# Six steps of a delta-rule loop in one block with named waits, and the last chunk's state product left out

## The chip, the cores and the metric

The kernel runs on one core of one Trainium2 chip. The metric is the device time of one execution in microseconds (us): the median of three runs, and beside it one profiled execution whose trace the rows below come from. PE is the engine for matrix products (PEld its weight load), DVE the vector engine, ACT the one for activation functions, POOL a second, slower vector engine, and SP the engine that here only issues DMA transfers. Each engine runs its own list of instructions in order and waits for another through semaphores, that is counters that one instruction raises and another waits on.

## The reference

Two layers, each a mixer and a feed-forward part with layer norms, on x of 2 x 1024 tokens by 256 features. The change touches the mixer of the second layer, a gated delta rule with 16 key heads of width 128 and two value heads for each. Cut to what matters:

```python
mixed = silu(causal_conv4(hidden @ W_qkv)); q, k, v = split(mixed)
z, beta, g = hidden @ W_z, sigmoid(hidden @ W_b), -exp(A_log) * softplus(hidden @ W_a + dt_bias)
q, k = l2norm(q) * 128 ** -0.5, l2norm(k)
# per head and chunk: decay = exp(gj[i] - gj[j]) below the diagonal, gj = cumsum(g)
attn = inverse(I + strictly_lower(beta * k @ k.T * decay))
v_corr, k_cd = attn @ (v * beta), attn @ (k * beta * exp(gj))
def chunk_step(st, j):                       # st: the state, 128 x 128
    v_new = v_corr[j] - k_cd[j] @ st
    out_c = exp(gj) * q[j] @ st + tril(q[j] @ k[j].T * decay) @ v_new
    st = st * exp(gj_last) + (k[j] * exp(gj_last - gj)).T @ v_new
    return st, out_c                         # only the outputs are used, not the last state
y = norm_w * rms_norm(out * silu(z));  result = y @ W_out
```

## The kernel before

All activations stay in SBUF. The mixer in question is `delta`; its work is cut into **slots**, one for each head h and batch half b. A half has 1024 tokens, that is NC = 8 chunks c of 128. The function `slot` writes the code of one slot for each of the five engines, and a slot is a piece of a software pipeline, with four parts that belong to different heads:

- **scan**: the recurrence over the 8 chunks of this slot's head. For chunk c, PE makes keys times state (L1139), DVE the correction `d_rest` (L1416), PE the new values (L1159, with `d_TT`, the inverse), ACT copies them out twice (`d_Und` with a decay as scale, L1285, and `d_Un`), PE adds `d_K`.T times `d_Und` to the state (the state product, L1175) and finishes the output (L1178), DVE updates the state (L1432) and gates the output (L1440). PE's product for the gate z of chunk c + 1 follows (L1097).
- **follow**: makes ready the next slot's head. ACT takes silu of its key and query (L1260), PE the sums of their squares (the norms, L1110) and the grams key x key and key x query (L1104), DVE weighs the grams with scales and decays `d_G` into `d_E` and `d_PT` (L1376). SP writes the 32x32 diagonal blocks of `d_E` to DRAM and reads them back as `d_blk` with one block in a partition row; POOL inverts them all in 62 steps that depend on one another (L1052, L1056); SP writes the result to DRAM and reads it back as `d_TTc` and `d_TT` (L976). DVE transposes (L1490), and PE, ACT and DVE put the 128x128 inverse together from 32x32 and 64x64 products (L1219 to L1253).
- **conv**: projects the head after that and applies the four taps: four pieces a stream (key, two values, query) on PE (L1088) into one wide pair of banks, then ACT and DVE (L1367) for the taps. It also loads the decays `d_G`, which ACT turns into exponentials (L1350) at the end of the slot.
- **past**: normalises and projects the second half of the output of the slot before. The normalisation needs a mean of squares (ACT squares, L1267; DVE reduces, L1391, and makes a first guess of the inverse root, L1386) and Newton steps on POOL (L1009), then POOL scales (L1024). The first half of a slot's own output is treated so inside the slot, from chunk 4 on.

The order on an engine is the order of the code: for each chunk c the parts stand one after another, as written out by hand. Two spare PSUM banks go round by a list of names (`names`, `take`). Each slot is a `stage` of its own: an `nc.Block` with its own semaphores, all counting from zero, and at its end a barrier of all engines that also clears them (L66). `delta` runs two slots ahead of the loop, a loop of 15 rounds with two slots each, and three slots behind it, so 35 blocks. In the names below, `o` is the other half (the one that is prepared) and `b` the one that is scanned.

```python
        nc.all_engine_barrier(sems_to_clear=range(min(ids), max(ids) + 1))     # L66, the end of stage
        step(0, -1, conv=True)
        step(1, -1, follow=True, conv=True, load_w=True)
        with nc.Fori(0, HEADS - 1, hint_back_edge=True) as h:
            step(0, h, scan=True, follow=True, conv=True, past=True, load_wo=True)
            step(1, h, scan=True, follow=True, conv=True, past=True, load_w=True)
```

## Time and profile before

| | |
|---|---|
| median of three runs | 3731.39 us (3729.07 to 3738.69) |
| profiled execution | 3726.74 us |
| its span in the trace | 3724.7 us |
| mean granted clock of PE | 0.887 |
| busy share: PE, PEld, DVE, ACT, POOL | 80%, 56%, 52%, 36%, 38% |
| DMA while the loop runs (800 to 3390 us) | 133.65 MB, 52 GB/s |

The span is what the trace covers from the first to the last instruction; the execution's own time lies 2.0 us above it. A row of a timeline gives the start, the duration, the engine (a q behind it is its issuing queue), the line of the kernel, the operation with output and inputs, how many instructions the row stands for, and in brackets how long the engine had been idle and what ended that. A granted clock of 1.00 is 2.4 GHz and 0.50 is 1.2 GHz.

### The profile page before, as it was taken

The page shows a single profiled execution, that of the slowest core. Times are in us where ns is not written, and L with a number is a line of the kernel's source. Part 1 is how long each engine was busy: PE and PEld are TensorE (multiplying, and loading weights), DVE is VectorE, ACT ScalarE, POOL GpSimd, SP SyncE. Part 2 cuts the span into 40 slices and gives each one's busy share as a digit, 9 for nine tenths or more (in the row PEclk, how much of TensorE's full clock was granted, in tenths as well). Part 3 has the DMA queues.
Part 4 walks back from the last instruction along what each step waited for, and adds up shares of the span by engine and source line. Part 5 has one row for each costly group of instructions (what it writes and reads, how often), then busy time and mean ns, then how long its engine had stood idle before and what let it go on. Part 6 is the DMA issues. An engine that isn't in the chain of part 4 may idle for free. (4 is left out here: it accounts for less than half of the span.)

```text
span 3724.7 us, 52734 instructions
## 1 busy us (share of the span) xinstructions
PE 2984.3 (80%) x18654; PEld 2088.3 (56%) x18654; DVE 1945.2 (52%) x3978; ACT 1345.6 (36%) x2601; POOL 1404.2 (38%) x3211
## 2 busy tenths in 40 slices
PE   6778565688888888888888888888888888887687
PEld 3444442566666666666666666666666666666333
DVE  5454543455555555555555555555555555553323
ACT  4332322333333344434443333433433334433211
POOL 0110212444444444444444444544454444443100
PEclk8778776799999999999999999999999999998889
DMA  1110002222232232322332233222233222221000
GB/s 42 40 30 10 24 14 37 51 46 57 47 59 48 58 53 46 52 46 51 50 61 46 53 53 52 46 52 49 57 51 60 48 50 52 46 52 35 1 24 23
DMA packets 377392, 164.50 MB, mean 44 GB/s; under 512 B 278016, under 2 KB 360832, under 8 KB 376704
## 3 DMA queue, kind: packets, MB, share of 16 engines
q1 hardware_dynamic: 377216, 161.80, 23.4%
q8 instruction: 154, 2.52, 0.3%
q14 instruction: 22, 0.18, 0.0%
HBM read 134.75 MB, written 19.66 MB: 41 GB/s over the span
## 5 line engine op out<-in xcount | busy, mean ns | idle before, releaser
L1088 PE MATMUL psum<-x,d_w 128*128 128x512 f32 x1024 | 507.2, 626 | 112.9 <-DVE d_cv L1367 51.8
L1285 ACT ACTIVATE d_Und<-psum,d_sc 128x128 f32<-128x128 f32 x512 | 159.9, 363 | 799.8 <-PE psum L1159 799.5
L1052 POOL TENSOR_TENSOR d_prod<-d_inv,d_blk 128x126 f32<-128x126 f32 (+22 forms) x992 | 349.5, 352 | 119.0 <-DMA d_blk<-blocks 43.7
L1056 POOL TENSOR_TENSOR d_inv<-d_inv,d_prod 128x126 f32<-128x126 f32 (+22 forms) x992 | 364.2, 367 | 77.8
L1097 PE MATMUL psum<-d_wz,x 128*128 128x256 f32 x1024 | 306.9, 428 | 90.6 <-PEq L66 90.6
L1088 PEld LDWEIGHTS psum<-x,d_w 128*128 128x128 f32 x1024 | 187.8, 198 | 294.3 <-issue 164.8
L1432 DVE SCALAR_TENSOR_TENSOR d_S<-d_S,d_mine,psum 128x128 f32<-128x128 f32 x384 | 116.1, 344 | 397.1 <-PE psum L1175 397.1
L1159 PE MATMUL psum<-d_rest,d_TT 128*128 128x128 f32 x896 | 180.1, 331 | 175.3 <-DVE d_rest L1416 172.3
L997 POOL COPY d_taps<-d_taps_all 128x16 f32 (+1 forms) x32 | 6.3, 196 | 785.8 <-issue 394.2
L1159 PEld LDWEIGHTS psum<-d_rest,d_TT 128*128 128x128 f32 x896 | 139.3, 219 | 272.9 <-DVE d_rest L1416 258.4
L1274 ACT ACTIVATE d_z<-psum 128x256 f32<-128x256 f32 x256 | 97.8, 382 | 504.2 <-PE psum L1097 504.2
L1097 PEld LDWEIGHTS psum<-d_wz,x 128*128 128x128 f32 x1024 | 197.5, 214 | 113.4 <-issue 94.4
L1128 PE MATMUL psum<-d_yq,d_wo 128*128 128x512 f32 x520 | 249.4, 614 | 9.1 <-DVE d_TT L1497 8.3
L1367 DVE SCALAR_TENSOR_TENSOR d_cv<-psum,d_taps,d_cv 128x1023 f32<-128x1023 f32 (+2 forms) x192 | 244.9, 1276 | 20.3 <-ACT d_cv L1316 17.9
L1416 DVE SCALAR_TENSOR_TENSOR d_rest<-psum,d_mine,d_V 128x128 f32<-128x128 f32 x448 | 135.7, 344 | 156.7 <-PE psum L1139 156.7
L1175 PE MATMUL psum<-d_Und,d_K 128*128 128x256 f32 x512 | 199.7, 477 | 21.0 <-ACT d_Und L1285 20.9
L1009 POOL TENSOR_TENSOR d_spare<-d_roots 128x24 f32<-128x24 f32 x102 | 22.9, 225 | 497.9 <-DVE d_roots L1386 492.6
L1178 PEld LDWEIGHTS psum<-d_Un,d_PT 128*128 128x128 f32 x1024 | 182.9, 223 | 21.3
L1178 PE MATMUL psum<-d_Un,d_PT 128*128 128x128 f32 x1024 | 179.2, 304 | 0.0
L1440 DVE SCALAR_TENSOR_TENSOR d_y<-psum,d_iq,d_z 128x256 f32<-128x256 f32 x256 | 122.9, 480 | 95.6 <-PE psum L1175 84.1
L1165 PE MATMUL psum<-d_S,d_qe 128*128 128x128 f32 x896 | 162.2, 312 | 0.0
L1128 PEld LDWEIGHTS psum<-d_yq,d_wo 128*128 128x128 f32 x520 | 95.3, 193 | 118.8 <-issue 81.0
(290 smaller groups left out, 6182.7 us busy)
## 6 DMA issues: line engine op xcount, KB each, us to landing
d_G<-rows SPq DMA_DIRECT2D x32, 1024.0 KB, 13.8
d_qe<-rows SPq DMA_DIRECT2D x32, 1024.0 KB, 12.3
d_blk<-blocks SPq DMA_DIRECT2D x64, 256.0 KB, 3.8
d_w<-in_w_heads SPq DMA_DIRECT2D x17, 512.0 KB, 3.5
d_inv<-seed SPq DMA_DIRECT2D x32, 256.0 KB, 12.5
blocks<-d_E SPq DMA_DIRECT2D x128, 64.0 KB, 2.1
solved<-d_inv SPq DMA_DIRECT2D x64, 128.0 KB, 2.9
d_TTc<-solved SPq DMA_DIRECT2D x128, 64.0 KB, 2.3
```

Source lines behind the costliest of these rows:

```text
L1052: pool.tensor_tensor(prod, T[:, 0:m, j:j + 1].to_broadcast([P, m, w]), mid(A[:, j, j + 1:], m), ALU.mult).then_inc(solve_step, 1)
L1056: pool.tensor_tensor(T[:, 0:m, j + 1:], T[:, 0:m, j + 1:], prod, ALU.add).then_inc(solve_step, 1)
L1088: mm = pe.matmul(wide[:, j * W:(j + 1) * W], t.w[:, kt, w * P:(w + 1) * P], x[:, kt, b * L + j * W:b * L + (j + 1) * W], start=kt == 0, st ...
L1097: mm = pe.matmul(pair(out), x[:, kt, b * L + c * C:b * L + (c + 1) * C], t.wz[:, kt, :], start=kt == 0, stop=kt == KT - 1)
L1128: mm = pe.matmul(out[:, :], t.wo[:, r, i * P:(i + 1) * P], t.yT[:, r, :], start=r == 0, stop=r == R - 1)
L1159: mm = pe.matmul(banks[3][:, r * P:(r + 1) * P], TT(b)[:, c * R + r, :], rest[:, r * P:(r + 1) * P], start=True, stop=True)
L1165: pe.matmul(banks[4][:, r * P:(r + 1) * P], qe(b)[:, c, r, :], t.S[:, r, :], start=r == 0, stop=False)
L1175: pe.matmul(pair(banks[2]), K(b)[:, c, :], t.Und[:, p, :], start=True, stop=True).then_inc(state_add, 1)
L1178: mm = pe.matmul(banks[4][:, r * P:(r + 1) * P], PT(b)[:, c, r, :], t.Un[:, p, r * P:(r + 1) * P], start=c == 0 and r == 0, stop=r == R - 1)
L1285: ins = act.activation(t.Und[:, p, r * P:(r + 1) * P], banks[3][:, r * P:(r + 1) * P], ACT.Copy, scale=sc(b)[:, 2, c, r:r + 1])
L1367: dve.scalar_tensor_tensor(out=out[:, j:], in0=wide[:, 0:L - j], scalar=t.taps[:, s, TAPS - 1 - j:TAPS - j], in1=out[:, j:], op0=ALU.mult, ...
L1416: ins = dve.scalar_tensor_tensor(out=t.rest[:, r * P:(r + 1) * P], in0=banks[2][:, r * P:(r + 1) * P], scalar=t.mine[:, b, NUPTO, c, r:r + 1],
```

## The change

`slot` becomes `steps`, which takes a list of slots and writes them into one block, and the loop runs 5 rounds of six slots (three heads) where it ran 15 rounds of two. The two slots ahead share a block, the three behind share one: 7 blocks instead of 35. Inside a block nothing is cleared; a class `Step` keeps, for each semaphore, its count at the start of a slot (`z`), and every wait counts from there. Where the barrier used to separate two slots, waits are added that name what has to be over (the helper `since`, which writes none where the count is zero).

Beside that, five things change:

1. At the head of a slot PE makes the first two pieces of the key projection right after the gate, the third ahead of the norm of the keys, the fourth behind it; before, all four stood behind that norm. The norm of the keys gets a spare bank (name "nk") instead of one of the two banks of the pieces, and the semaphores `norms`, `norms_read` and `z_moved` go.
2. In the last chunk the copies `d_Und` and the state product are left out, whose result nothing read.
3. DVE's reduce and guess for the first half of the output move from chunk 4 to chunk 5, behind that chunk's taps.
4. POOL copies the tables of a slot when the scan, the taps and the exponentials of the slot before are done; ACT's exponentials raise `G_ready` for it. SP issues the loads of `d_qe` and of the seed once the last output of the slot before is made.
5. PE waits for the loads of weights where it first uses them.

```diff
+class Step:
+    def __init__(self, before, b, h, scan=False, follow=False, ...):
+        base = before.uses if before else 0
+        self.at = {n: base + i for i, n in enumerate(names)}
+        self.z = before.after if before else dict.fromkeys(SEMAPHORES, 0)
...
+        self.after = {n: self.z[n] + here[n] for n in SEMAPHORES}
+def steps(nc, k, banks, t, a, x, *todo):
+    plan = []
+    for b, h, on in todo:
+        plan.append(Step(plan[-1] if plan else None, b, h, **on))
...
+    def since(eng, sem, n):
+        if n > 0:
+            eng.wait_ge(sem, n)
...
         def _(sp):
+            for it in plan:
                 if follow:
+                    since(sp, outs, z["outs"])
                     sp.dma_start(qe(o)...).then_inc(decay_in, 16)
                     sp.dma_start(t.inv[:, :], a.seed).then_inc(seed_in, 16)
...
         def _(pool):
+                if follow:
+                    since(pool, rest_ready, z["rest_ready"])
+                    pool.tensor_copy(mine(o), ...).then_inc(mine_ready, 1)
                 if conv:
+                    since(pool, tapped, z["tapped"])
+                    since(pool, G_ready, z["G_ready"])
                     pool.tensor_copy(t.taps[:, :, :], ...).then_inc(taps_ready, 1)
...
         def _(pe):
                 for c in range(NC):
+                    if c == 0:
+                        since(pe, w_in, z["w_in"])
                     if scan and c == 0:
                         gate(0)
+                    if conv and c == 0:
+                        piece(0, 0)
+                        piece(0, 1)
...
+                    if scan and c == 0:
+                        since(pe, free6, (it.before.uses + 1) // 2 if before else 0)
+                        since(pe, free7, it.before.uses // 2 if before else 0)
                     if scan:
-                        if c: pe.wait_ge(news_moved, c)
+                        since(pe, news_moved, z["news_moved"] + c)
...
                     if follow and c == 0:
+                        since(pe, PT_ready, z["PT_ready"])
                         pe.wait_ge(silu_done, z["silu_done"] + 1)
                         gram(0, key(o))
...
-                    if scan:
+                    if scan and c < NC - 1:
                         pe.wait_ge(decayed, z["decayed"] + c + 1)
                         pe.matmul(pair(banks[2]), K(b)[:, c, :], t.Und[:, p, :], ...).then_inc(state_add, 1)
...
+                    if conv and c == 0:
+                        piece(0, 2)
                     if follow and c == 0:
+                        out = take("nk")
                         pe.wait_ge(squared, z["squared"] + 1)
-                        norm(banks[0], t.E...).then_inc(norms, 1)
+                        norm(out, t.E...).then_inc(spare_ready, 1)
                     if conv and c == 0:
-                        for i in range(4):
-                            piece(0, i)
+                        piece(0, 3)
...
         def _(act):
                     if follow and c == 0:
+                        since(act, keys_seen, z["keys_seen"])
+                        since(act, tapped, z["tapped"] - 3)
                         silu(0, key(o), t.ck[:, :])
...
+                    if c == 0:
+                        since(act, spare_ready, before.uses if before else 0)
                     if follow and c == 0:
                         act.activation(t.E..., key(o), ACT.Square).then_inc(squared, 1)
...
         def _(dve):
                     if follow and c == 0:
...
+                        since(dve, G_ready, z["G_ready"])
                         weigh(0, 1, t.E, E_ready)
...
-                    if scan and c == 4:
+                    if scan and c == 5:
                         rms(first + 1, t.var[:, :])
...
-        with nc.Fori(0, HEADS - 1, hint_back_edge=True) as h:
-            step(0, h, scan=True, follow=True, conv=True, past=True, load_wo=True)
-            step(1, h, scan=True, follow=True, conv=True, past=True, load_w=True)
+        with nc.Fori(0, (HEADS - 1) // BODY, hint_back_edge=True) as n:
+            run(*((b, n * BODY + i, dict(load_wo=True, **all_on) if b == 0 else dict(load_w=True, **all_on))
+                  for i in range(BODY) for b in range(B)))
```

What the change moves is seen best in the engines' lists. The first place is PE at the boundary of two slots of the loop. `d_TT`, `d_blk` are the last 64x64 products of the assembly, `d_wz`, `x` the gate, `x`, `d_w` the pieces, `d_V`, `d_TT` the first new values, `d_key` the grams, `ones`, `d_E` and `ones`, `d_blk` the norms of keys and queries. Before:

```order
L1253 MATMUL psum<-d_TT,d_blk 64x64 x16
L63 UNCONDITIONAL_BRANCH
L1068 UNCONDITIONAL_BRANCH
L1097 MATMUL psum<-d_wz,x 128x256 x2
L1159 MATMUL psum<-d_V,d_TT 128x128 x2
L1104 MATMUL psum<-d_key 128x128 x4
L1175 MATMUL psum<-d_Und,d_K 128x256
L1178 MATMUL psum<-d_Un,d_PT 128x128 x2
L1097 MATMUL psum<-d_wz,x 128x256 x2
L1110 MATMUL psum<-ones,d_E 128x1 x8
L1088 MATMUL psum<-x,d_w 128x512 x4
L1110 MATMUL psum<-ones,d_blk 128x1 x8
```

And the same place in the changed kernel, between two slots of one block:

```order
L1326 MATMUL psum<-d_TT,d_blk 64x64 x16
L1155 MATMUL psum<-d_wz,x 128x256 x2
L1146 MATMUL psum<-x,d_w 128x512 x2
L1225 MATMUL psum<-d_V,d_TT 128x128 x2
L1162 MATMUL psum<-d_key 128x128 x4
L1242 MATMUL psum<-d_Und,d_K 128x256
L1248 MATMUL psum<-d_Un,d_PT 128x128 x2
L1155 MATMUL psum<-d_wz,x 128x256 x2
L1146 MATMUL psum<-x,d_w 128x512
L1168 MATMUL psum<-ones,d_E 128x1 x8
L1146 MATMUL psum<-x,d_w 128x512
L1168 MATMUL psum<-ones,d_blk 128x1 x8
```

The branches of the block's end are gone, two pieces stand ahead of the first new values, one ahead of the norm of the keys, and one is left between the two norms.

The second place is DVE from chunk 4 to chunk 6. `d_S` is the state, `d_y` the gated output, `d_ss`, `d_var`, `d_rstd` the reduce and guess, `d_rest` the correction, `d_cv` the taps. Before:

```order
L1440 SCALAR_TENSOR_TENSOR d_y<-psum,d_iq,d_z 128x256
L1391 TENSOR_REDUCE d_ss<-d_yq 128x8
L1393 TENSOR_SCALAR d_var<-d_ss 128x8
L1386 TENSOR_SCALAR d_rstd<-d_var 128x8
L1416 SCALAR_TENSOR_TENSOR d_rest<-psum,d_mine,d_V 128x128 x2
L1367 SCALAR_TENSOR_TENSOR d_cv<-psum,d_taps,d_cv 128x1023
L1432 SCALAR_TENSOR_TENSOR d_S<-d_S,d_mine,psum 128x128 x2
L1440 SCALAR_TENSOR_TENSOR d_y<-psum,d_iq,d_z 128x256
L1367 SCALAR_TENSOR_TENSOR d_cv<-psum,d_taps,d_cv 128x1022
L1367 SCALAR_TENSOR_TENSOR d_cv<-psum,d_taps,d_cv 128x1021
L1416 SCALAR_TENSOR_TENSOR d_rest<-psum,d_mine,d_V 128x128 x2
```

The same stretch in the changed kernel:

```order
L1535 SCALAR_TENSOR_TENSOR d_y<-psum,d_iq,d_z 128x256
L1510 SCALAR_TENSOR_TENSOR d_rest<-psum,d_mine,d_V 128x128 x2
L1461 SCALAR_TENSOR_TENSOR d_cv<-psum,d_taps,d_cv 128x1023
L1527 SCALAR_TENSOR_TENSOR d_S<-d_S,d_mine,psum 128x128 x2
L1535 SCALAR_TENSOR_TENSOR d_y<-psum,d_iq,d_z 128x256
L1461 SCALAR_TENSOR_TENSOR d_cv<-psum,d_taps,d_cv 128x1022
L1461 SCALAR_TENSOR_TENSOR d_cv<-psum,d_taps,d_cv 128x1021
L1485 TENSOR_REDUCE d_ss<-d_yq 128x8
L1487 TENSOR_SCALAR d_var<-d_ss 128x8
L1480 TENSOR_SCALAR d_rstd<-d_var 128x8
L1510 SCALAR_TENSOR_TENSOR d_rest<-psum,d_mine,d_V 128x128 x2
```

The three instructions of reduce and guess stood ahead of the correction of chunk 5 and now stand ahead of that of chunk 6.

The third place is PE in the last chunk, from the first 32x32 products (`d_Tc`, `d_E`) to the second kind (`d_prod`, `d_TTc`). Before:

```order
L1219 MATMUL psum<-d_Tc,d_E 32x32 x32
L1139 MATMUL psum<-d_S,d_key 128x256
L1159 MATMUL psum<-d_rest,d_TT 128x128 x2
L1165 MATMUL psum<-d_S,d_qe 128x128 x2
L1175 MATMUL psum<-d_Und,d_K 128x256
L1178 MATMUL psum<-d_Un,d_PT 128x128 x2
L1229 MATMUL psum<-d_prod,d_TTc 32x32
```

In the changed kernel:

```order
L1291 MATMUL psum<-d_Tc,d_E 32x32 x32
L1202 MATMUL psum<-d_S,d_key 128x256
L1225 MATMUL psum<-d_rest,d_TT 128x128 x2
L1231 MATMUL psum<-d_S,d_qe 128x128 x2
L1248 MATMUL psum<-d_Un,d_PT 128x128 x2
L1301 MATMUL psum<-d_prod,d_TTc 32x32
```

The state product (`d_Und`, `d_K`) is gone; the rest stands as it stood.

## Rows read from the trace of the kernel before

**Rows 1.** POOL's timeline, the first copies: start us, us, engine, line, operation, idle before

```profile
707.41 0.25 POOL L1002 COPY d_mine<-d_tab 128x80 f32 x1
...
3357.29 0.25 POOL L1002 COPY d_mine<-d_tab 128x80 f32<-128x80 f32 x1 [26.33 <-issue]
```

**Rows 2.** PE's timeline through one slot of the loop, with its neighbours' edges

```profile
1498.97 2.05 PE L1253 MATMUL psum<-d_TT,d_blk 64*64 64x64 f32 x32
1503.30 1.10 PE L1097 MATMUL psum<-d_wz,x 128*128 128x256 f32 x4 [2.28 <-PEq L66]
...
1505.66 2.08 PE L1104 MATMUL psum<-d_key 128*128 128x128 f32 x8 [0.71 <-ACT d_key L1260]
...
1513.29 3.70 PE L1088 MATMUL psum<-x,d_w 128*128 128x512 f32 x8 [0.26 <-DVE d_sums L1448]
...
1557.35 1.22 PE L1159 MATMUL psum<-d_rest,d_TT 128*128 128x128 f32 x4 [4.01 <-DVE d_rest L1416]
...
1572.84 2.11 PE L1219 MATMUL psum<-d_Tc,d_E 32*32 32x32 f32 x64 [0.93 <-ACT d_yq L1267]
...
1578.21 1.22 PE L1175 MATMUL psum<-d_Und,d_K 128*128 128x256 f32 x2
...
1588.19 2.04 PE L1253 MATMUL psum<-d_TT,d_blk 64*64 64x64 f32 x32
...
1593.71 0.79 PE L1097 MATMUL psum<-d_wz,x 128*128 128x256 f32 x1 [3.48 <-PEq L66]
```

**Rows 3.** DVE's timeline in the same slot

```profile
1513.07 0.17 DVE L1448 TENSOR_SCALAR d_sums<-psum 128x8 f32<-128x8 f32 x1 [3.10 <-PE psum L1110]
...
1518.70 0.17 DVE L1463 TENSOR_SCALAR d_sums<-psum 128x8 f32<-128x8 f32 x1 [1.33 <-PE psum L1110]
...
1520.14 2.16 DVE L1376 SCALAR_TENSOR_TENSOR d_E<-psum,d_sc,d_G 128x128 f32<-128x128 f32 x8 [0.28 <-PE psum L1104]
...
1555.14 1.22 DVE L1391 TENSOR_REDUCE d_ss<-d_yq 128x8 f32<-128x1024 f32 x1 [3.64 <-ACT d_yq L1263]
...
1561.80 2.59 DVE L1367 SCALAR_TENSOR_TENSOR d_cv<-psum,d_taps,d_cv 128x1022 f32<-128x1022 f32 x2
...
1570.43 2.12 DVE L1490 STREAM_TRANSPOSE d_Tc<-d_TTc 32x512 f32<-32x512 f32 x3
```

**Rows 4.** The issuing queue of SP in the same slot, its last four loads

```profile
1563.79 2.08 SPq L976 DMA_DIRECT2D d_TT<-solved  x4
```

**Rows 5.** DMA issues of the run: transfer, queue, count, KB each, median us to landing

```profile
d_TT<-solved SPq DMA_DIRECT2D x128, 64.0 KB, 2.4
```

**Rows 6.** Groups by line, the transposes: count | busy us, mean ns | idle before, releaser

```profile
L1490 DVE STREAM_TRANSPOSE d_Tc<-d_TTc 32x512 f32<-32x512 f32 x96 | 67.1, 698 | 26.0 <-DMA d_TT<-solved 25.2
```

**Rows 7.** Who waits for whom, PE at block boundaries: us, times, longest

```profile
PE psum L1097 <- PEq L66: 90.6, 32, 3.6
```

**Rows 8.** ACT's timeline at the boundary

```profile
1499.79 2.44 ACT L1350 ACTIVATE d_G<-d_G,d_ngc 128x128 f32<-128x128 f32 x8
1503.25 1.28 ACT L1260 ACT_TABLE_LOAD   x1 [1.02 <-PEq L66]
1504.55 1.06 ACT L1260 ACTIVATE d_key<-d_ck 128x1024 f32<-128x1024 f32 x1
```

**Rows 9.** Busy time by engine in three stretches; behind POOL: granted clock, DMA share, GB/s

```profile
1505.70:1511.20 5.50, 5.50 (x20) 4.96 (x21) 0.91 (x2) 5.01 (x9) 0.00 (x0) 0.50 0.94 79
1557.35:1561.20 3.85, 3.85 (x15) 3.52 (x16) 1.74 (x3) 0.90 (x3) 2.79 (x15) 0.50 0.71 116
1572.84:1582.04 9.20, 8.49 (x176) 7.56 (x176) 2.28 (x4) 6.17 (x15) 0.00 (x0) 0.81 0.06 18
```

**Rows 10.** POOL's timeline, the first Newton step and the scaling of one half

```profile
1557.75 0.20 POOL L1009 TENSOR_TENSOR d_spare<-d_rstd 128x8 f32<-128x8 f32 x1
...
1561.15 1.90 POOL L1024 TENSOR_TENSOR d_y<-d_y,d_rstd 128x1024 f32<-128x1024 f32 x1
```

**Rows 11.** DMA queues from 800 to 3390 us: packets, MB, share of 16 engines

```profile
q8 instruction: 133, 2.18, 0.3%
```

More of the change, by code:

```diff
@@ L1070, in _ @@
             count = 0
-            def take(name):
-                nonlocal count
-                assert at[name] == count, (name, names, count)
-                if count >= 2:
-                    pe.wait_ge(free[count % 2], count // 2)
-                count += 1
-                return spare(name)
-            def piece(s, i):
-                j, kt = divmod(i, KT)
-                w = wcols[CONV[s]]
-                if i == 0 and s:
-                    pe.wait_ge(tapped, s)
-                if i == 0 and s == 0 and follow:
-                    pe.wait_ge(norms_read, 1)
-                mm = pe.matmul(wide[:, j * W:(j + 1) * W], t.w[:, kt, w * P:(w + 1) * P],
-                               x[:, kt, b * L + j * W:b * L + (j + 1) * W], start=kt == 0, stop=kt == KT - 1)
-                if i == 3:
-                    mm.then_inc(product, 1)
@@ L1093, in gate @@
-            def gate(c):
-                out = take(f"z{c}")
-                for kt in range(KT):
-                    mm = pe.matmul(pair(out), x[:, kt, b * L + c * C:b * L + (c + 1) * C], t.wz[:, kt, :],
-                                   start=kt == 0, stop=kt == KT - 1)
-                mm.then_inc(spare_ready, 1)
-            def gram(half, rhs):
-                for c in range(4 * half, 4 * half + 4):
-                    mm = pe.matmul(cut(banks[5], c % 4), cut(key(o), c), cut(rhs, c), start=True, stop=True)
-                mm.then_inc(grams, 1)
@@ L1107, in norm @@
-            def norm(out, s):
-                for c in range(NC):
-                    mm = pe.matmul(out[:, c:c + 1], cut(s, c), k.ones[:, 0:1], start=True, stop=True)
-                return mm
-            def turn(name, parts):
-                out = take(name)
-                for i, m in enumerate(parts):
-                    mm = pe.transpose(cut(out, i), m, k.ident[:, :])
-                mm.then_inc(spare_ready, 1)
-            def turn_y(name, half, i):
-                turn(name, [t.y[:, half, 2 * i + c, r * P:(r + 1) * P] for r in range(R) for c in range(2)])
```

1103 lines of the change are left out of this document (596 added, 507 removed).

## The prediction

> **What bounds the kernel now.** I read the chip's page first, then one slot of the loop as a timeline of each engine, then who waits for whom. A slot is one (head, batch half) step of the loop; the page gives 30 of them to 15 rounds. POOL's first copies show how long they are: from the first loop slot at 707.41 to the slot behind the loop at 3357.29 there are 30 slots [rows 1], 2649.9 us, or 88.3 each. So 71% of the span is this loop, and the sum is made on it. I follow one slot, from the last 64x64 product of the slot before it, which ends at 1498.97 + 2.05 = 1501.02, to its own last one, at 1588.19 + 2.04 = 1590.23 [rows 2]: 89.2. The reader is to see five stretches in it that follow one another:
>
> (a) 21.3: to the last masked gram (d_E), which ends at 1520.14 + 2.16 = 1522.30 [rows 3];
> (b) 45.4: d_E goes out, POOL solves the 32x32 blocks, and the result comes back. The last four loads (d_TT) are issued from 1563.79 to 1565.87 [rows 4] and need 2.4 to land [rows 5], so they are in at about 1567.7;
> (c) 2.7: nobody waits for them; DVE gets to the transposes that read them at 1570.43 [rows 3];
> (d) 2.4: transposes, 2.12, and the step to PE's first 32x32 product at 1572.84 [rows 2, 3];
> (e) 17.4: from there to the end of the slot.
>
> In (a) PE, ACT and DVE work at the head of the slot, in (e) PE is nearly always busy; (b) runs beside the state scan of PE, DVE and ACT, and today the scan is the later one, by (c). Over the whole run the transposes waited only 25.2 us for d_TT, in 32 slots [rows 6]. This is the point of the forecast: whatever the scan wins beyond (c) is lost to (b).
>
> **The change part by part.**
>
> *Barriers.* At a boundary inside a round PE idles 2.28, at the jump back 3.48 [rows 2]; all 32 such waits sum to 90.6 [rows 7]. Of the 30 boundaries ahead of loop slots 25 go, and 5 stay (one ahead of each six). Where one goes, PE has its next gate and two convolution pieces queued, and they wait for nothing that is late: the bank is free when DVE has copied the first 64x64 half, and the taps of the slot before are done. So the 2.28 are filled. The next wait is for ACT: its exponentials end at 1499.79 + 2.44 = 1502.23, and the table load and silu that now come 1.02 later take 1.28 + 1.06, so the key is there at 1504.6 instead of 1505.6 [rows 8]. PE comes to it at 1501.0 + 0.9 (gate) + 1.8 (two of the four pieces that took 3.70 [rows 2]) + 0.5 = 1504.2, and waits 0.4 where it waited 0.71 [rows 2].
>
> *The clock.* After the boundary and that wait the granted clock was 0.50, its lower level (1.2 GHz), for the 5.5 us from 1505.70, with PE busy in all of them [rows 9]. With PE busy through the boundary I expect the upper level there: 5.5 at half speed are 2.75 lost. If it drops all the same, they stay in the sum.
>
> *Pieces moved.* Three pieces (2.77) now stand ahead of the norm of the keys, one (0.92) between it and the norm of the queries. DVE got the first norm at 1513.07, 12.0 after the end of the slot before, and the second after a wait of 1.33 [rows 3]. New: 12.0 - 2.3 - 0.3 - 2.75 + 2.8 = 9.5 for the first; from it to the last d_E row 1522.30 - 1513.07 = 9.2 less the 1.33 and some 0.3 of smaller waits, 7.6, since the second norm is then early. So (a) = 17.1.
>
> *(b)* has the same 62 dependent POOL steps and the same DMAs: 45.4. The d_qe load and the seed now start as soon as the last chunk's output is made, so they end before POOL wants them; they cannot shorten (b).
>
> *The variance of the output (reduce, guess) moves from DVE's chunk 4 to chunk 5.* Today DVE waits in chunk 4 for ACT's squares until 1555.14 [rows 3] and the correction of chunk 5 stands behind: PE idles 4.01 [rows 2], and its next 3.85 busy microseconds run at clock 0.50 [rows 9]. Behind the move PE waits only for the correction itself (0.6 plus hand-overs, 0.9): -3.1, and -1.9 if the clock holds. The reduce now stands behind two taps (2.59 from 1561.80 [rows 3]), and the correction of chunk 6 behind it, 1.6 later; but at that place PE has two pieces to do that wait for the same taps (1.8), so that only 0.3 shows. POOL starts its Newton steps later: from 1557.75 to the end of the normalisation at 1561.15 + 1.90 it needed 5.3 [rows 10]. Counted from the new end of the reduce, 56.0 into the slot, that ends at 61.3; PE wants it at 60.6. This 0.7 is hidden by (b): the transposes cannot begin before 17.1 + 45.4 = 62.5. Without that cover it would cost 0.7.
>
> *What is late next.* DVE came to the transposes 69.4 into the slot; less 4.2 from (a), 3.1, 1.9, plus 0.3, it comes at 60.5. The loads land at 62.5. So (c) is 0 and DVE waits about 2 us; behind DVE's wait stands only chunk 7, which PE starts after the same product anyway. Of the 9 us that the scan wins, (b) takes 2 back.
>
> *The last chunk's state product.* PE's two passes at 1578.21 show 1.22 [rows 2]. ACT loses two copies, mostly hidden behind PE's d_qe product. The first 9.2 us of (e) ran at a mean clock of 0.81 [rows 9], and there the 32x32 products stay; so of the 1.22, between none of it (if PE then waits for ACT's next copy instead) and all, I take -0.9: (e) = 16.5.
>
> Sum of a slot inside a round: 17.1 + 45.4 + 0 + 2.4 + 16.5 = 81.4, against 88.3: 6.9, times 25 = 172. A first slot of six keeps the barrier; its key norm comes 2.77 later and DVE's 1.6 of waits go, so (a) is about 21.4 and the slot 85.7: 2.6 times 5 = 13. Around the loop three more boundaries go, at 90.6/32 = 2.8 each, and two state products: 10. The jump back over a body three times as long I price at 4 in all (0 to 5 x 3.48 [rows 2]). Together 172 + 13 + 10 - 4 = 191. The profiled execution took 3726.7; that gives 3536, and as the median of the runs is 4.7 above it, 3540.
>
> **A rule that speaks against the change.** In the loop one instruction queue alone moved anything, 133 packets in 2590 us [rows 11]. So one engine's code is brought again in every slot, and the others' stays. The Trainium skill, "Runtime: NRT & Kernel Launch", section "Instruction fetch mechanics", says that most engines hold 512 instructions and TensorE 2048, that they are refilled in order, mostly hidden, and that a taken branch out of that window stalls for a fetch. By it DVE, ACT and POOL, whose loop bodies triple, would begin to fetch, and stall at the jump; the trace agrees that today they don't fetch, and no run here shows the stall. By its hidden refill the sum stays at 3540.
>
> **The rivals.**
>
> *Tail and head at full clock (3490).* If PE, kept busy, holds the upper level in (e) too, its 8.49 busy microseconds at 0.81 [rows 9] shrink by 1.6: 79.8 a slot, 40 us less in 25 slots; with the rest a little better, 3490. Against it: the 32x32 products and the waits around them stay, and DVE's wait for the loads adds idle time just ahead of them.
>
> *The head keeps its price (3610).* If the clock falls at the slot's start all the same, (a) is 19.9, a slot 84.2, and the gain 4.1 x 25 + 13 + 10 - 4 = 122: 3610. For it: the 64x64 products just ahead of the boundary are small ones; against it: nothing but the gap lay between them and the slow stretch [rows 2, 9].
>
> *The slots don't overlap (3645).* If one of the new named waits is as strict as the barrier, all 30 slots are like the first of six: 2.6 x 30 + 10 = 88. I find none: each names work that is done before the engine gets there, except ACT's exponentials.
>
> *Slower: the code is fetched on the path (3750).* Should DVE, ACT and POOL stop for each packet as PE stops at a jump (3.48), with two such stops a slot in (a) or (e), where their work is on the path, 30 x 7 = 210 is lost: 3750. It decides from 191 / 30 = 6.4 a slot on. Against it: PE's own 133 packets, 4.5 a slot, leave no wait of PE inside a slot that isn't some engine's.
>
> **How the numbers follow.** Chances: the forecast 0.62, full clock 0.12, head keeps its price 0.16, no overlap 0.06, fetch on the path 0.04. The range, 3485 to 3620, reaches to the two neighbours (3490 and 3610) and leaves out the last two rivals, 0.10, and what lies beyond; the unknown sizes, (b) one microsecond either way (25 us) and the last chunk's product none or all (9 us less or 27 more), lie inside it. About 0.3% is what a measurement of this kernel can tell from no change. Faster by more than that holds in all cases but the last: 0.95; within 0.3% 0.01; slower 0.04.
>
> **What would show it.** In the new profile: the POOL copies of slots of one round some 81 apart, with one of 85 to 86 in six; no PE idle of 2.28 between a 64x64 product and the next gate inside a round; granted clock 1.0 over the first 15 us of such a slot; the first d_E group 17 us after the last 64x64 product; PE's 4.01 in chunk 5 below 1; DVE waiting for d_TT in most slots, some 50 us in all instead of 25.2; PE's share of the span up by 4 points. The forecast is wrong if the transposes still don't wait (then the scan is still the bound, and some wait in it was missed), if the head of the slot still shows clock 0.50, or if ACT, DVE or POOL show waits that no semaphore ended.

## The result: faster, by a little over half of what was forecast

The changed kernel takes 3628.1 us (median of four runs, 3614.3 to 3636.7); the kernel before takes 3730.2 beside it. The ratio is 0.9719, with a 95% interval of 0.9681 to 0.9757: 102 us gained, where 191 were forecast, and the time lies above the range. The profiled execution took 3614.3, its span 3612.3.

First the changed kernel's groups by line (count | busy us, mean ns | idle before, releaser). They answer to the waits of the kernel before at the boundary, in chunk 5 and at the transposes [rows 2, 6, 7].

```profile
L1155 PE MATMUL psum<-d_wz,x 128*128 128x256 f32 x1024 | 273.8, 391 | 16.9 <-PEq L66 16.9
L1225 PE MATMUL psum<-d_rest,d_TT 128*128 128x128 f32 x896 | 178.4, 330 | 96.3 <-DVE d_rest L1510 96.2
L1586 DVE STREAM_TRANSPOSE d_Tc<-d_TTc 32x512 f32<-32x512 f32 x96 | 67.3, 701 | 67.7 <-DMA d_TT<-solved 66.8
L1291 PE MATMUL psum<-d_Tc,d_E 32*32 32x32 f32 x2048 | 81.5, 207 | 82.4 <-DVE d_Tc L1586 80.5 <-ACT d_yq L1347 1.9
```

The waits that the change was to take away are gone or halved: PE's at barriers fell from 90.6 to 16.9 us, its waits for the correction to 96.3 (175.3 on the page of before). DVE's transposes now wait 66.8 us for the loads of the inverse instead of 25.2, as the forecast says they must. In the kernel before all of the 25.2 lay in the slot just ahead of the loop and the one just behind it; now 28 of the 30 loop slots wait as well, 39.5 us in all. The last row is the one that the forecast had no term for: PE stands idle 82.4 us ahead of the first 32x32 products (L1291; 48.6 in the kernel before), and some 62 of them (28 before) lie in the 30 loop slots.

One slot inside a round, PE's timeline (start us, us, engine, line, operation, idle before):

```profile
1039.16 2.05 PE L1326 MATMUL psum<-d_TT,d_blk 64*64 64x64 f32 x32
1041.14 1.13 PE L1155 MATMUL psum<-d_wz,x 128*128 128x256 f32 x4
1042.11 1.88 PE L1146 MATMUL psum<-x,d_w 128*128 128x512 f32 x4
1043.82 0.61 PE L1225 MATMUL psum<-d_V,d_TT 128*128 128x128 f32 x4
1044.94 1.13 PE L1162 MATMUL psum<-d_key 128*128 128x128 f32 x8 [0.51 <-ACT d_key L1340]
...
1090.72 0.68 PE L1225 MATMUL psum<-d_rest,d_TT 128*128 128x128 f32 x4 [0.80 <-DVE d_rest L1510]
...
1096.58 1.98 PE L1146 MATMUL psum<-x,d_w 128*128 128x512 f32 x4 [1.86 <-DVE d_cv L1461]
1098.72 0.68 PE L1225 MATMUL psum<-d_rest,d_TT 128*128 128x128 f32 x4 [0.17 <-DVE d_rest L1510]
...
1107.20 3.40 PE L1291 MATMUL psum<-d_Tc,d_E 32*32 32x32 f32 x64 [2.60 <-DVE d_Tc L1586]
```

and DVE's at three places of it, which answer to [rows 3]:

```profile
1050.39 0.17 DVE L1543 TENSOR_SCALAR d_sums<-psum 128x8 f32<-128x8 f32 x1 [2.86 <-PE psum L1168]
...
1056.55 2.16 DVE L1470 SCALAR_TENSOR_TENSOR d_E<-psum,d_sc,d_G 128x128 f32<-128x128 f32 x8 [1.03 <-PE psum L1162]
...
1104.92 2.13 DVE L1586 STREAM_TRANSPOSE d_Tc<-d_TTc 32x512 f32<-32x512 f32 x3 [1.88 <-DMA d_TT<-solved]
```

The gate follows the last 64x64 products without a gap, where PE idled 2.28 [rows 2]; the 4.01 of chunk 5 are 0.80 (the two rows behind it are chunk 6). But the 32x32 products, which took 2.11 [rows 2], take 3.40 here, behind an idle time of 2.60. Busy time by engine in this slot, in three stretches (up to the last d_E; from there to the 32x32 products; the tail behind; then the granted clock, DMA share and GB/s):

```profile
1041.20:1058.70 17.50, 16.99 (x87) 14.23 (x87) 8.70 (x31) 12.70 (x22) 3.13 (x14) 0.81 0.01 4
1058.70:1107.20 48.50, 40.43 (x199) 27.49 (x198) 31.81 (x70) 14.12 (x31) 37.32 (x83) 0.99 0.30 60
1107.20:1128.80 21.60, 20.80 (x247) 15.98 (x247) 8.87 (x12) 7.71 (x19) 1.12 (x2) 0.62 0.23 51
```

In the tail PE is busy for 20.80 of 21.60 us at a mean clock of 0.62. Its first 16.5 us ran at the lower level throughout, the rest at the upper one:

```profile
1107.20:1123.70 16.50, 15.71 (x180) 11.89 (x181) 6.31 (x9) 5.29 (x12) 1.12 (x2) 0.50 0.18 38
1123.70:1128.80 5.10, 5.10 (x68) 4.09 (x66) 2.56 (x3) 2.42 (x7) 0.00 (x0) 1.00 0.39 91
```

Other slots fare better. The same three stretches of a later slot:

```profile
1391.30:1407.70 16.40, 14.54 (x87) 11.54 (x87) 8.59 (x31) 12.74 (x22) 2.18 (x11) 1.00 0.01 1
1407.70:1455.15 47.45, 40.17 (x197) 27.23 (x197) 31.81 (x70) 14.13 (x31) 37.14 (x86) 1.00 0.32 61
1455.15:1471.80 16.65, 15.56 (x247) 12.23 (x247) 8.77 (x12) 7.73 (x19) 2.18 (x2) 0.90 0.42 44
```

The same code takes 80.5 us here and 87.6 there, and 4.95 of the 7.1 lie in the tail.

The following table is worked out from the traces over the 30 loop slots of each kernel: the way to the last d_E, which is (a) of the prediction; from there to the first 32x32 product, which is (b) to (d); the tail (e); PE's idle time just ahead of the 32x32 products (with fillers there, ahead of the fillers and behind them); and the mean clock in the tail. In the last row chunk 7 has moved out of (e) into (b-d). PE's idle time inside the tail is 0.9 to 1.1 us in every row. The runs of the second half are told below; the ratio is to the kernel before on the same chip.

| kernel | (a) | (b-d) | (e) | slot | idle ahead | clock in (e) | median us | ratio (interval) |
|---|---|---|---|---|---|---|---|---|
| before | 20.1 | 50.5 | 17.7 | 88.3 | 0.92 | 0.88 | 3731 | 1 |
| changed | 17.8 | 48.2 | 18.9 | 85.0 | 2.08 | 0.75 | 3628 | 0.972 (0.968 to 0.976) |
| five fillers | 18.0 | 52.0 | 16.2 | 86.1 | 0.88 | 0.95 | 3645 | 0.976 (0.973 to 0.979) |
| two fillers | 17.7 | 49.3 | 15.9 | 82.9 | 0.98 | 0.97 | 3560 | 0.953 (0.950 to 0.955) |
| two fillers behind | 17.6 | 48.3 | 19.1 | 84.9 | 1.83 | 0.90 | 3634 | 0.974 (0.971 to 0.976) |
| reduce in chunk 4 | 17.7 | 50.8 | 17.8 | 86.3 | 0.92 | 0.83 | 3657 | 0.979 (0.976 to 0.982) |
| before, reduce in chunk 5 | 20.6 | 48.2 | 20.1 | 88.9 | 1.94 | 0.74 | 3748 | 1.002 (0.999 to 1.005) |
| before, two fillers | 19.6 | 52.3 | 16.7 | 88.7 | 0.93 | 0.95 | 3740 | 1.002 (1.000 to 1.004) |
| chunk 7 ahead, loads later | 18.1 | 49.4 | 15.0 | 82.5 | 0.27 | 0.86 | 3535 | 0.946 (0.944 to 0.948) |

### The profile page after: what moved, and what is told of

Its sections match the earlier page's. It is cut to its first block and busy times, and to the rows that moved or that the text cites. A ratio compares the mean times of both kernels' runs of the same rounds, so it can differ in the third digit from the quotient of the medians.

```text
span 3612.3 us, 51979 instructions
## 1 busy us (share of the span) xinstructions
PE 2985.1 (83%) x18582; PEld 2078.7 (58%) x18590; DVE 1939.9 (54%) x3978; ACT 1323.0 (37%) x2537; POOL 1412.8 (39%) x3211
## 5 line engine op out<-in xcount | busy, mean ns | idle before, releaser
L1146 PE MATMUL psum<-x,d_w 128*128 128x512 f32 x1024 | 528.5, 638 | 115.0 <-DVE d_cv L1461 74.6
L1366 ACT ACTIVATE d_Und<-psum,d_sc 128x128 f32<-128x128 f32 x448 | 140.9, 368 | 715.2 <-PE psum L1225 714.5
L1155 PE MATMUL psum<-d_wz,x 128*128 128x256 f32 x1024 | 273.8, 391 | 16.9 <-PEq L66 16.9
L1186 PE MATMUL psum<-d_yq,d_wo 128*128 128x512 f32 x520 | 282.4, 689 | 4.1 <-DVE d_TT L1593 3.3
L1225 PE MATMUL psum<-d_rest,d_TT 128*128 128x128 f32 x896 | 178.4, 330 | 96.3 <-DVE d_rest L1510 96.2
L1461 DVE SCALAR_TENSOR_TENSOR d_cv<-psum,d_taps,d_cv 128x1023 f32<-128x1023 f32 (+2 forms) x192 | 245.0, 1276 | 20.6 <-ACT d_cv L1402 18.2
L1155 PEld LDWEIGHTS psum<-d_wz,x 128*128 128x128 f32 x1024 | 178.9, 195 | 33.7 <-issue 17.8
L1186 PEld LDWEIGHTS psum<-d_yq,d_wo 128*128 128x128 f32 x520 | 111.5, 223 | 131.0 <-issue 103.4
L1248 PEld LDWEIGHTS psum<-d_Un,d_PT 128*128 128x128 f32 x1024 | 167.4, 210 | 12.9 <-ACT d_Un L1370 0.2
L1242 PE MATMUL psum<-d_Und,d_K 128*128 128x256 f32 x448 | 149.9, 417 | 28.7 <-ACT d_Und L1366 28.7
L1248 PE MATMUL psum<-d_Un,d_PT 128*128 128x128 f32 x1024 | 171.0, 294 | 0.0
## 6 DMA issues: line engine op xcount, KB each, us to landing
d_G<-rows SPq DMA_DIRECT2D x32, 1024.0 KB, 13.9
```

The costliest lines, as they stand in the source:

```text
L1146: mm = pe.matmul(wide[:, j * W:(j + 1) * W], t.w[:, kt, w * P:(w + 1) * P], x[:, kt, b * L + j * W:b * L + (j + 1) * W], start=kt == 0, st ...
L1155: mm = pe.matmul(pair(out), x[:, kt, b * L + c * C:b * L + (c + 1) * C], t.wz[:, kt, :], start=kt == 0, stop=kt == KT - 1)
L1186: mm = pe.matmul(out[:, :], t.wo[:, r, i * P:(i + 1) * P], t.yT[:, r, :], start=r == 0, stop=r == R - 1)
L1225: mm = pe.matmul(banks[3][:, r * P:(r + 1) * P], TT(b)[:, c * R + r, :], rest[:, r * P:(r + 1) * P], start=True, stop=True)
L1242: pe.matmul(pair(banks[2]), K(b)[:, c, :], t.Und[:, p, :], start=True, stop=True).then_inc(state_add, 1)
L1248: mm = pe.matmul(banks[4][:, r * P:(r + 1) * P], PT(b)[:, c, r, :], t.Un[:, p, r * P:(r + 1) * P], start=c == 0 and r == 0, stop=r == R - 1)
```

## The experiments

**Is it the clock?** After the result the theory was: the tail is long because PE is idle ahead of it and the granted clock falls. Its rivals were hand-overs between the engines in the tail, and code that is fetched. The first run fills the idle time with products that nobody reads, called fillers here.

```diff
                         out = take("x32")
+                        for _ in range(5):
+                            pe.matmul(out[:, :], k.ident[:, :], x[:, 0, 0:W], start=True, stop=True)
                         pe.wait_ge(turned, z["turned"] + 1)
```

> The changed kernel with five additional products of 128x512 on PE (some 0.47 us each at the upper clock level, 2.35 in all) ahead of the wait for the transposes, written into the bank that the 32x32 products overwrite next. Nothing else is touched. Theory 1 (clock): the tail of a slot is 18.9 us instead of the 16.5 of the forecast because PE is idle for 2.1 us ahead of the 32x32 products and the granted clock then falls; with that time filled the tail's clock rises from 0.75 to 0.88 or more, the tail is 16.5 to 17.3, and the time falls by 50 to 70, to 3560 to 3580. Theory 2 (hand-overs): the tail is long because of waits between the engines in it, whatever the clock; the products are only additional work, and the time is 3630 to 3655. Theory 3 (code): the tail is long because engines wait for code that is fetched; the same 3630 to 3655.

Measured: 3645, ratio 0.9758. The clock in the tail rose to 0.95 and the tail fell by 2.8 us, more than expected; but the time didn't fall, and by itself it lies in the range of the two rivals. The price of a product was wrong: each of these 128x512 products shows as two instructions. PE's timeline of this run:

```profile
1542.78 4.56 PE L1288 MATMUL psum<-x,ident 128*128 128x512 f32 x10 [0.93 <-ACT d_yq L1349]
```

Five take 4.56 us, 0.91 each, and the way to the 32x32 products grew by 3.7. So the tail's length does follow the clock: the hand-overs and the code in it are as they were, and PE's idle time in it is 1.1 us against 0.9. And the filling has to be smaller than the gap. The next run has two in place of five.

```diff
+                        for _ in range(2):
+                            pe.matmul(out[:, :], k.ident[:, :], x[:, 0, 0:W], start=True, stop=True)
```

> As the run with five filling products, but with two: there the five took 4.56 us (0.91 each, not 0.47 as I had reckoned), and the way to the 32x32 products grew by 3.7 us while the tail shrank by 2.8 at a clock of 0.95. Two take 1.8 us, less than the idle time of 2.1 that they fill. Theory 1 (clock): the way to the 32x32 products grows by at most 1, the tail's clock is 0.85 to 0.95 and the tail 16.2 to 17.2: 1 to 2.5 us a slot less, 3555 to 3600. If the filling has to be complete for the clock to hold, 3615 to 3640, with the tail's clock still near 0.75.

Measured: 3560, ratio 0.9525, inside the expectation: some 70 us faster than the changed kernel, though with additional work. In 28 of 30 slots PE's gap right ahead of the 32x32 products is at most 0.42 and the tail 15.8 on average. What stays is a wait of up to 0.93 for ACT, now ahead of the fillers; the kernel before has it too [rows 2]. One slot's tail in this run, and PE's rows at its start:

```profile
1514.70:1530.30 15.60, 14.49 (x248) 11.06 (x247) 8.77 (x12) 7.73 (x19) 0.25 (x1) 1.00 0.56 64
```

```profile
1512.80 1.98 PE L1288 MATMUL psum<-x,ident 128*128 128x512 f32 x4 [0.93 <-ACT d_yq L1349]
1514.72 2.11 PE L1293 MATMUL psum<-d_Tc,d_E 32*32 32x32 f32 x64
```

The tail's work took PE 20.80 busy microseconds at clock 0.62 in the slot shown first and takes 14.49 at 1.00 here.

**Is it the idle time, or too little large work?** The fillers do two things at once. The same two were put behind the 32x32 products, so that the gap stays.

```diff
                         mm.then_inc(spare_ready, 1)
+                    if follow and scan and c == 6:
+                        for _ in range(2):
+                            pe.matmul(banks[3][:, :], k.ident[:, :], x[:, 0, 0:W], start=True, stop=True)
```

> The changed kernel with the same two filling products (1.8 us at the upper clock level), but behind the first 32x32 products instead of ahead of the wait, so that PE stays idle for some 2 us where it did. It asks whether the clock falls because of the idle time or because the tail holds too little of PE's large products. If it is the idle time: the tail's clock stays near 0.75, the products take up to 3.6 us at the lower level, the tail is 20.5 to 22, and the time 3665 to 3720. If it is the share of large products: the clock holds at 0.9, the tail is 17.5 to 18.5, and the time 3585 to 3630.

Measured: 3634, ratio 0.9736, between the two expectations and not told apart from the changed kernel. The gap stayed (1.83), the clock in the tail rose to 0.90, and the products cost what they brought: 19.1 against 18.9. So the idle time is not the whole cause. Of the way from 0.75 to 0.97, some two thirds come with the added products even where the gap stays; the rest came with the shorter gap.

The changed kernel itself shows that the clock can fall with no idle time at all. In the head of the slot shown first it fell at 1052.0, and PE had been busy without a break for the 7 us before; in the last 3.5 of them it made the norms, products of 128x1 (L1168), with one piece between them:

```profile
1045.00:1052.00 7.00, 7.00 (x47) 5.89 (x47) 2.42 (x11) 6.97 (x12) 0.00 (x0) 1.00 0.00 0
1052.00:1058.70 6.70, 6.70 (x29) 6.27 (x30) 5.59 (x21) 1.99 (x5) 2.73 (x12) 0.50 0.00 0
```

In 22 of the 25 heads inside a round it falls so, 10.4 to 12.2 us into the slot, during the norms or just behind them. Nor does the gap tell the clock slot by slot: 0.93 us ahead of one tail of the changed kernel left it at 0.74, 3.29 ahead of another at 0.81. That the tail is long because the clock falls is shown; which of PE's work and which idle time the clock follows stays open.

**The same in the kernel before.** If the forecast missed an effect of waiting for the loads, the single edit that brings the scan there early should show it without any change of the blocks: the kernel before, with only the reduce and guess moved.

```diff
-                if scan and c == 4:
+                if scan and c == 5:
                     rms(first + 1, t.var[:, :])
```

> The kernel before, with only the reduce and guess of the output's first half moved from chunk 4 to chunk 5 on DVE. The scan comes to the transposes some 4 us earlier, of which the loads of the inverse let 2.5 through. By the working of the forecast, without a change of the tail: 2.5 x 30 = 76 less than before, 3655 to 3665. Theory 1 (clock): PE now waits for the loads ahead of the 32x32 products, the granted clock of the tail falls below the 0.88 that it has in the kernel before, and 1 to 2.4 us a slot are lost again: 3680 to 3730.

Measured: 3748, ratio 1.002 (0.9987 to 1.0054): no change, even above the range for the clock. In the trace the way from the last d_E to the 32x32 products fell by 2.3, from 50.5 to 48.2, where 2.5 were expected, and the tail grew by 2.4, from 17.7 to 20.1. One slot of this run on PE:

```profile
1491.12 3.40 PE L1219 MATMUL psum<-d_Tc,d_E 32*32 32x32 f32 x64 [2.13 <-DVE d_Tc L1490]
```

and its tail:

```profile
1491.10:1513.40 22.30, 21.57 (x248) 16.53 (x248) 8.86 (x12) 8.22 (x21) 0.23 (x1) 0.62 0.01 1
```

The gain of 2.3 us is given back in a tail whose clock falls (0.74 on average, 0.88 before), in the old kernel, with barriers and all; the head grew by 0.5 besides. Next, the two fillers in the kernel before, at the same place:

```diff
                     out = take("x32")
+                    for _ in range(2):
+                        pe.matmul(out[:, :], k.ident[:, :], x[:, 0, 0:W], start=True, stop=True)
                     pe.wait_ge(turned, 1)
```

> The kernel before with two filling products ahead of the wait for the transposes, where PE is idle for 0.92 us in each slot and the tail's clock is 0.88. The 32x32 products begin 0.9 later or less. If the idle time sets the clock there too, the tail falls from 17.7 to 16.2, 0.6 to 1.5 a slot less: 3690 to 3720. If the filling does nothing for the clock: 3735 to 3765.

Measured: 3740, ratio 1.0023: the same. The tail did fall to 16.7 at clock 0.95, but the 32x32 products began 1.84 later, not 0.9. The idle time of 0.92 wasn't filled: it is a wait for ACT, and the fillers stand behind it (27.8 us in 30 slots, 0.93 each):

```profile
L1216 PE MATMUL psum<-x,ident 128*128 128x512 f32 x128 | 64.1, 624 | 27.8 <-ACT d_yq L1269 27.8
```

So the work costs what the clock brings, and the clock rose from 0.88 to 0.95 with the same idle time ahead: again the added products alone did that.

**The other direction:** the changed kernel with the reduce back in chunk 4.

```diff
-                    if scan and c == 5:
+                    if scan and c == 4:
                         rms(first + 1, t.var[:, :])
```

> The changed kernel with the reduce and the guess of the output's first half back in chunk 4 on DVE. The wait of some 4 us in chunk 5 returns, so the scan comes to the transposes 3 to 5 us later, and they wait no more for the loads (66.8 us in all now). Theory 1 (clock): PE's idle time ahead of the 32x32 products falls back to 0.9, the tail's clock rises, and the tail gives back 1.2 to 2.4 of the 2 to 3 us that the scan loses: 3620 to 3670. Theory 2 (hand-overs): nothing is given back, 30 x 2 to 3 are lost: 3690 to 3720.

Measured: 3657, ratio 0.9794, in the range of the clock theory and far from that of the hand-overs. The scan's way is 2.5 longer, the gap is back at 0.92, and the tail gives 1.2 of it back. So this edit, which brings PE's wait of 4 us in chunk 5 down to 0.8, is worth some 30 us here and nothing in the kernel before.

**What the parts are worth.** First the state product back in the last chunk:

```diff
-                    if scan and c < NC - 1:
+                    if scan:
                         pe.wait_ge(decayed, z["decayed"] + c + 1)
...
-                    if scan and c < NC - 1:
+                    if scan:
                         for r in range(R):
                             ins = act.activation(t.Und[:, p, r * P:(r + 1) * P], banks[3][:, r * P:(r + 1) * P], ACT.Copy,
```

> The changed kernel with the last chunk's state product and its two copies on ACT put back. By the forecast it is worth 0.9 a slot, 30 times: 3655. If the copies delay ACT's next copy as well, up to 1.8 a slot: 3680. If what lies around hides it: 3628, the same.

Measured: 3648, ratio 0.9759, 15 to 20 us slower by the medians and the ratios; the intervals overlap, so neither nothing nor 27 is excluded. Then two slots a block:

```diff
-BODY = 3
+BODY = 1
```

> The changed kernel with two slots a block (15 rounds, as before) instead of six, the rest unchanged. 15 slots instead of 5 stand behind a barrier. By the traces such a slot takes 90.0 us and one inside a round 84.0, so 10 x 6 = 60 are lost: 3690. By the forecast's sizes (85.7 and 81.4) 43: 3670. Theory 3 (code): the round is a third as long, the additional 84 code packets go away, and if they cost time in the long round some of it comes back: below 3650.

Measured: 3676, ratio 0.9843: 48 us slower for ten more barriers, 4.8 each, near the forecast's sizes (43). No gain from the shorter code shows.

**A version that does without the gap.** Chunk 7 of the scan needs nothing of the inverse, yet stands behind the wait for it. The edit puts it ahead on PE, with the DVE and ACT steps that go with it (the transposes leave chunk 6 and stand behind the correction of chunk 7, ACT's copy of the 32x32 result moves to chunk 7 too):

```diff
-                    if follow and c == 6:
+                    if follow and c == 7:
                         out = take("x32")
...
+                    if scan and c == 7:
...
+                        project("o0", 0)
                     if follow and c == 7:
                         out = take("y32")
...
-                            project(f"o{i}", i)
+                        project("o1", 1)
...
                         ins.then_inc(rest_ready, 1)
...
+                    if follow and c == 7:
+                        dve.wait_ge(back_in, z["back_in"] + 16 * 2 * NB32)
...
+                            ins = dve.transpose(t.Tc[rows, :, at_col:at_col + S32], t.TTc[rows, :, :])
...
                     if conv and c % 2:
                         tap(c // 2, 1)
```

> The changed kernel with chunk 7 of the scan moved ahead of the wait for the inverse: on PE chunk 7's products stand ahead of the first 32x32 products, the two output projections stand one behind each kind of 32x32 products, DVE transposes behind chunk 7's correction, ACT copies the 32x32 result behind chunk 7's values. All the arithmetic is the same. Theory 1 (clock): PE's idle time of 2.1 us is filled with work that has to be done anyway, some 4 us of it leave the tail, and the tail's clock holds at 0.85 or more: the tail is 11.5 to 13.5 instead of 18.9, the way to it at most 1 longer, 5 us a slot less: 3450 to 3520. Theory 2 (hand-overs): what leaves the tail comes back as waits between the 32x32 products, the copies and the 64x64 products, and the tail is 15 or more: 3530 to 3620.

Measured: 3606, ratio 0.9636 (0.962 to 0.9653): faster than the changed kernel, but far from the expectation by the clock and in the range of the one by hand-overs. In 20 slots the tail was 14.0 to 17.3, where 11.5 to 13.5 were expected; in the other ten it was 21 to 23, with up to 8.8 us of idle PE in it. PE's wait in these ten and its timeline in one of them:

```profile
PE psum L1319 <- issue: 69.4, 10, 8.4
```

```profile
2139.31 0.65 PE L1319 MATMUL psum<-d_Tc,d_E 64*64 64x64 f32 x8 [0.37 <-DVE d_TT L1596]
2148.40 2.39 PE L1319 MATMUL psum<-d_Tc,d_E 64*64 64x64 f32 x21 [8.44 <-issue]
```

PE stops in the middle of a group of products and waits for nothing that a semaphore shows. DMA in this slot: SP issued the loads of d_qe (1024 KB) and of the seed at 2131.1, right behind the last output, and the DMA engines were full:

```profile
2139.80:2145.00 5.20, 0.16 (x3) 0.08 (x2) 2.47 (x3) 0.00 (x0) 0.00 (x0) 0.76 1.00 75
2145.00:2148.40 3.40, 0.00 (x1) 0.00 (x1) 0.00 (x0) 0.00 (x0) 0.00 (x0) 0.50 0.46 108
```

The DMA queues follow (packets, MB, share of 16 engines). From 2131 to 2145 only data moved:

```profile
q1 hardware_dynamic: 947, 0.97, 86.4%
```

From 2145 to 2148.4 the next packet of code comes, and PE goes on at 2148.40:

```profile
q8 instruction: 1, 0.02, 2.4%
```

It is so in all ten waits: a packet of this queue starts 2.2 to 3.0 us before PE goes on.

The next run changes one wait, so that SP issues both loads after the last 64x64 products:

```diff
                     since(sp, outs, z["outs"])
+                    since(sp, spare_ready, before.uses if before else 0)
```

> The run with chunk 7 moved ahead took 3606, not 3450 to 3520: in 10 of its slots PE stands still in the middle of the 64x64 products for up to 8.4 us with no semaphore to wait for, while all DMA engines are busy with the loads of d_qe and the seed, and a packet of PE's code moves only when these are through. Here SP issues the two loads after the last 64x64 products of the slot before (one more wait), everything else as in that run. Theory (code behind the loads): the idle time in the tail falls from 3.5 to about 1.1 us in every slot, the tail is 14 to 16.5, the slot 81 to 82: 3500 to 3530. If the stall has another cause, it stays, and the time is 3590 to 3620.

Measured: 3535 (3529 to 3543), ratio 0.9459 (0.9442 to 0.9475), at the upper end of the expectation. The wait of 69.4 us at L1319 with no releaser is gone from the list, and the tail is 13.9 to 16.4 in all 30 slots. So the early loads made PE stand still, and the packet of code behind them is what the trace shows it waiting for. It is the fastest kernel of this study: 93 us less than the changed kernel, some 200 less than before. Its clock is still full in none of its tails (0.77 to 0.94).

The same with ten slots a block:

```diff
-BODY = 3
+BODY = 5
```

> As the run before it in this list, with ten slots a block instead of six (3 rounds). Two barriers less, each worth 5 to 7 us by the difference of 48 us for ten between two and six slots a block: 8 to 14 less than its neighbour. If a longer body costs time for code, it is slower than its neighbour.

Measured: 3543, ratio 0.947: not faster than its neighbour (0.9459), the intervals overlap. The two barriers' 8 to 14 us don't show. And the later loads with the two fillers, in the changed kernel's own order:

```diff
                     since(sp, outs, z["outs"])
+                    since(sp, spare_ready, before.uses if before else 0)
...
+                        for _ in range(2):
+                            pe.matmul(out[:, :], k.ident[:, :], x[:, 0, 0:W], start=True, stop=True)
```

> The run with two filling products (3560), with the loads of d_qe and of the seed issued after the last 64x64 products of the slot before. If the early loads delay PE's code or the loads of the inverse in the changed kernel's own order too, some of the first slots' time comes back: 3530 to 3550. If not, the same as without: 3552 to 3570; if POOL then waits for the seed, slower.

Measured: 3563, ratio 0.9519, the same as without the later loads (0.9525). In that order the early loads cost nothing that shows.

## Why the prediction was wrong, step by step

- **Bound and stretches:** right. The slot is (a) to (e), and with the scan faster the loads of the inverse come last: the transposes wait for them in 28 of the 30 loop slots, 1.3 us a slot, where about 2 were forecast. (The prediction read the 25.2 us of before [rows 6] as spread over the slots; none of them lay in the loop.)
- **(a) = 17.1:** 17.1 inside a round, 21.2 (21.4 forecast) behind a barrier. But that is luck, for two misses cancel in it: the clock stays at the upper level in only 3 of 30 heads (the slot at 1391.3 is one), in the others it falls for a part of the head (0.81 in the slot shown); and a head at the upper level takes 16.4, 0.7 less than reckoned. The prediction named "the head of the slot still shows clock 0.50" as a sign of being wrong, and that sign came. It laid the slow stretch to the gap at the boundary; without the gap the clock falls all the same, later in the head.
- **(b) = 45.4:** 45.9 from d_E to the last load; (c) is nil, as forecast. With (d), 48.1 inside a round (47.8 forecast) and 48.7 behind a barrier.
- **Moved reduce:** PE's wait in chunk 5 became 0.79 on average (0.9 forecast). In chunk 6 its waits for the taps and the correction grew from 1.1 to 2.0, where 0.3 more was reckoned; like the later POOL, that is hidden by (b).
- **State product:** 27 us by the working, 15 to 20 by the run that puts it back, with intervals that overlap: not settled.
- **(e) = 16.5: this is the step that failed.** It is 18.9 inside a round and 19.2 in a first slot. The sum took the tail of before, with its clock, and subtracted. It let DVE wait 2 us for the loads, and "behind DVE's wait stands only chunk 7", so that this wait had a length but no consequence. But PE waits there too (2.08 us ahead of the 32x32 products instead of 0.92), the mean clock of the tail fell from 0.88 to 0.75, and its 247 instructions, most of them small products, take as much longer as the runs with fillers show. The prediction named the consequence once, as an argument against the rival of a full clock ("adds idle time just ahead of them"), and didn't price it. No rival had a slower clock in the tail.
- **The sum:** 25 x (18.9 - 16.5) + 5 x (19.2 - 16.5) = 73 of the 78 us by which the profiled execution exceeds the forecast (3614 against 3536); (b) to (d) add 25 x 0.3 + 5 x 0.9 = 12, and what lies around the loop gave 6 more than was reckoned.
- **Rivals:** a full clock in the tail is what the two fillers bring (3560); as a rival to the change itself it was wrong in sign. Two others lie near the measured time, but neither for its reason. By "The head keeps its price" (3610) (a) is 19.9, and 17.1 was measured. By "The slots don't overlap" (3645) all slots are like those behind a barrier, but a slot inside a round takes 84.2 on average and one behind a barrier 89.1. The fetching of more code did begin, as the prediction has it from the Trainium skill ("Runtime: NRT & Kernel Launch", "Instruction fetch mechanics"): the page of the changed kernel shows

```profile
q8 instruction: 149, 2.44, 0.3%
q14 instruction: 106, 0.87, 0.1%
```

with 84 packets more in the second queue than the 22 of before. In the changed kernel nothing shows that this cost time: two slots a block, where that queue moved 20 packets, were slower and not faster. That agrees with this section of the Trainium skill, which calls the refill mostly hidden. In the reordered kernel with the early loads it was not hidden: there the ten waits behind which a packet of the first queue came took 69.4 us.

## What to carry to other kernels

When an edit makes one chain early for a wait that another chain sets, price not only the wait but what the engine that waits does next: here PE idled 2 us instead of 1 ahead of many small products, they took 2.4 us longer in the kernel before, and that was the whole gain of 2.3. Look for work in the order that doesn't need the late result and put it ahead of the wait; that was worth 22 us here by itself, and 93 once the large loads no longer held up the code. And when a large load is started earlier, ask what else moves over DMA at that time, code included.

## What was not expected of the hardware

- Beside a PE gap of 2.60 us the granted clock fell and stayed at 0.50 for 16.5 us of a tail in which PE was busy for 15.7 of them. That stretch holds the 32x32 products, those of chunk 7 and most of the two projections; with two 128x512 products (1.8 us) added ahead of it or in it, the tails ran at 0.97 and 0.90 on average. In the kernel before with the reduce moved, 1.0 us more of idle time ahead of the tail came with 2.4 us more of tail.
- The clock also fell with PE busy throughout: in 22 heads of the changed kernel, during 128x1 products or just behind them, with no PE gap in the 6 us before.
- The same code of a slot inside a round takes 80.4 to 87.8 us in one execution.
- PE stood still for up to 8.4 us while its next code waited behind data: ten such waits, 69.4 us in all. In the one shown the DMA share was 1.00 for 5.2 us of it.
